# Stacks of bf16 parts written as whole rows and read back in three loads each

**Profiler page.** How to read it: one execution, slowest core, us unless ns; L and a number is a source line. 1 busy time by engine, 2 the same in 40 slices (tenths; PEclk the granted TensorE clock), 3 DMA queues, 4 the chain that set the end, 5 groups by cost and what they waited for, 6 DMA issues and landing times. The chain is left out here.

```text
span 1921.7 us, 25786 instructions
## 1 busy us (share of the span) xinstructions
PE 1386.2 (72%) x9552; PEld 944.8 (49%) x9552; DVE 990.5 (52%) x3125; ACT 607.6 (32%) x1513; POOL 413.7 (22%) x281
## 2 busy tenths in 40 slices
PE   0006438698878976898869877897779876985697
PEld 0005326455655564655645566455555555554445
DVE  3742055456636652655546653666355654665271
ACT  0002203155214613253315522352315431450243
POOL 3751422031204021311203110401212120410000
PEclk9997558579775987599757977598858976796689
DMA  2625017201440018001620136001900153000500
GB/s 115 162 75 93 2 35 130 41 2 29 100 86 3 10 42 164 3 1 28 136 53 2 28 71 116 3 10 38 157 15 1 28 119 68 2 20 10 84 1 10
DMA packets 51229, 100.62 MB, mean 52 GB/s; under 512 B 15098, under 2 KB 37415, under 8 KB 50256
## 3 DMA queue, kind: packets, MB, share of 16 engines
q1 hardware_dynamic: 45188, 89.46, 22.8%
q0 software_dynamic: 4608, 4.66, 0.9%
q10 hardware_dynamic: 1300, 4.70, 0.6%
HBM read 70.50 MB, written 27.32 MB: 51 GB/s over the span
## 5 line engine op out<-in xcount | busy, mean ns | idle before, releaser
L1302 DVE TENSOR_REDUCE mxh<-ps 105x1 f32<-105x263 f32 x960 | 357.3, 423 | 311.8 <-PE ps L799 305.4
L799 PE MATMUL ps<-sk,sa 112*105 112x263 bf16 x960 | 296.8, 393 | 110.5 <-DMA sk<-part_d 86.8
L1014 ACT ACTIVATE pT<-ps 105x263 f32<-105x263 f32 x960 | 306.5, 397 | 191.8 <-PE ps L824 189.2
L799 PEld LDWEIGHTS ps<-sk,sa 112*105 112x105 bf16 x960 | 136.4, 161 | 253.0 <-issue 126.4
L824 PE MATMUL ps<-sa,sk 115*105 115x263 bf16 x960 | 229.4, 313 | 12.5 <-ACT pT L1014 6.8
L651 PE MATMUL ps<-yT_nd,w_s 96*128 96x263 f32 (+3 forms) x640 | 200.6, 477 | 7.6 <-issue 3.7
L641 PE MATMUL ps<-ident,xn 105*96 105x105 f32 x160 | 27.0, 329 | 213.1 <-PEq L1346 179.1
L824 PEld LDWEIGHTS ps<-sa,sk 115*105 115x105 bf16 x960 | 123.0, 136 | 89.8 <-ACT pT L1014 79.3
L651 PEld LDWEIGHTS ps<-yT_nd,w_s 96*128 96x128 f32 (+3 forms) x640 | 140.0, 226 | 50.0 <-issue 18.5
L838 PE MATMUL ps<-pT,va 105*32 105x263 f32 x1920 | 139.0, 409 | 5.2 <-ACT pT L1014 5.2
L1168 DVE TENSOR_REDUCE top<-ps 105x12 f32<-105x768 f32 x80 | 76.4, 955 | 122.2 <-PE ps L676 120.5
(11 more groups left out here) (158 smaller groups left out, 1819.5 us busy)
## 6 DMA issues: line engine op xcount, KB each, us to landing
pq<-part_d SPq DMA_DIRECT2D x56, 197.2 KB, 6.1
pk<-part_d SPq DMA_DIRECT2D x56, 197.2 KB, 7.2
sa<-part_d SPq DMA_DIRECT2D x56, 197.2 KB, 5.8
sk<-part_d SPq DMA_DIRECT2D x56, 197.2 KB, 6.1
part_d<-work SPq DMA_DIRECT2D x48, 197.2 KB, 5.8
fk_nd<-prob_row SPq DMA_DIRECT2D x8, 861.3 KB, 5.2
part_d<-gT_w SPq DMA_DIRECT2D x24, 197.2 KB, 5.2
part_d<-pT SPq DMA_DIRECT2D x24, 197.2 KB, 7.4
```

Of the source, the lines that this page charges most:

```text
L799: pe.matmul(ps[0:TP, a_bank["s1", item], 0:n], sa[0:SK, h, cols(t)], sk[0:SK, h, W2C * half:W2C * half + n], start=True, stop=True).then_i ...
L1014: act.activation(pT[:, n % 2, i % GH, W2C * half:W2C * (half + 1)], ps[0:TP, a_bank["s2", 2 * i + half], 0:W2C], ACT.Exp, scale=DH ** -0.5 ...
L1302: dve.tensor_reduce(mxh[:, h, t, half:half + 1], ps[0:TP, a_bank["s1", item], 0:W2C - half], AX.X, ALU.max).then_inc(q["s1_free"], 1)
```

**Timings so far.**

| | us |
|---|---|
| median of 3 runs | 1913.67 |
| lowest, highest | 1904.64, 1925.94 |
| profiled execution, its own time | 1923.42 |
| its span in the trace | 1921.7 |
| PE busy | 1386.2 (72%) |
| PEld busy | 944.8 (49%) |
| DVE busy | 990.5 (52%) |
| ACT busy | 607.6 (32%) |
| POOL busy | 413.7 (22%) |

**Reference program.**

```python
q = split_heads(x @ Wq)                      # linear attention
data_dash = jnp.einsum('bhsd,md->bhsm', data_normalizer * data, proj)
...
stab = jnp.max(data_dash, axis=-1, keepdims=True)
return ratio * (jnp.exp(data_dash - diag - stab) + EPS)
...
qkv = x_qkv.reshape(B, N, 3, NUM_HEADS, HEAD_DIM).transpose(2, 0, 3, 1, 4)   # mixture block
attn = jax.nn.softmax(jnp.einsum('bhqd,bhkd->bhqk', q, k) * scale, axis=-1)
x_attn = jnp.einsum('bhqk,bhkd->bhqd', attn, v)
```

**Modification.** The seven pairs of parts are put in another order. In DRAM the parts of a stack now lie one behind the other as rows of one tensor (for `sk` part 0 is written twice, so that part 2 can be followed by part 0). A stack is read back in three loads of 48, 32 and 32 partitions, all behind one wait for all stores of this stack; before it was read in seven loads of 16 partitions, each behind the wait for its own part. The counts of the waits follow.

```diff
--- before.py
+++ after.py
@@ -22,9 +22,13 @@
 CH = 96
 NPART = 3
 
-PART_A = (0, 0, 0, 1, 1, 1, 2)
-PART_B = (0, 1, 2, 0, 1, 2, 0)
+PART_A = (0, 1, 2, 0, 1, 0, 1)
+PART_B = (1, 2, 0, 2, 0, 0, 1)
 BLOCKS = len(PART_A)
+ROWS_A, ROWS_B = (0, 1, 2), (0, 1, 2, 0)
+READS_A = ((0, 3, 0), (3, 2, 0), (5, 2, 0))
+READS_B = ((0, 3, 1), (3, 2, 2), (5, 2, 0))
+READS = 3
 SK = BLOCKS * DH
 ONES_FROM = 96
 E = 4
@@ -161,7 +165,10 @@
         sorted_x = nc.dram_tensor("sorted_x", [B * N, C], F32).ap()
         score_row = nc.dram_tensor("score_row", [B, 1, N], F32).ap()
         prob_row = nc.dram_tensor("prob_row", [1, E * K], F32).ap()
-        part_d = [nc.dram_tensor(f"part_d{i}", [NPART, C, KP], BF16).ap() for i in range(4)]
+        part_rows = (ROWS_A, ROWS_A, ROWS_A, ROWS_B)
+        part_reads = (READS_A, READS_A, READS_A, READS_B)
+        part_d = [nc.dram_tensor(f"part_d{i}", [2, DH * len(r), H // 2 * KP], BF16).ap()
+                  for i, r in enumerate(part_rows)]
 
 
         ident = sb("ident", [128, 128])
@@ -451,7 +458,7 @@
                  "prob_out prob_in ym chain kept hi_b mid_b lo_b stack_b ones neg_parts neg_in s1_ready "
                  "s1_free s2_ready s2_free p_used pv_free res stored").split()
         q = {n: sem("q_" + n) for n in names}
-        away_sem = [[sem(f"q_away{i}{k}") for k in range(NPART)] for i in range(4)]
+        away_sem = [sem(f"q_away{i}") for i in range(4)]
         split = part + part_b
         ready = [sem(f"q_ps_ready{i}") for i in range(len(FIRST_BANK))]
         free = [sem(f"q_ps_free{i}") for i in range(len(FIRST_BANK))]
@@ -527,18 +534,20 @@
 
                         sp.wait_ge(q[signal], count)
                         src = split[i]
-                        sp.dma_start(part_d[i][part].rearrange("(g p) c -> p g c", g=2),
-                                     src[:, part, :, :]).then_inc(away_sem[i][part], 16)
-
-                    def back(i, part):
-
-                        sp.wait_ge(away_sem[i][part], 16)
-                        dst, order = ((pq, PART_A), (pk, PART_A), (sa, PART_A), (sk, PART_B))[i]
-                        for r, k in enumerate(order):
+                        for r, k in enumerate(part_rows[i]):
                             if k == part:
-                                sp.dma_start(dst[DH * r:DH * (r + 1), :, :].rearrange("d (g h) c -> d g (h c)", g=2),
-                                             part_d[i][part].rearrange("(g d h) c -> d g (h c)", g=2, d=DH)).then_inc(
-                                    q[("stack_q", "stack_k", "stack_b", "stack_b")[i]], 16)
+                                sp.dma_start(
+                                    part_d[i][:, DH * r:DH * (r + 1), :].rearrange("g d (h c) -> (d h) g c", c=KP),
+                                    src[:, part, :, :]).then_inc(away_sem[i], 16)
+
+                    def back(i):
+
+                        sp.wait_ge(away_sem[i], 16 * len(part_rows[i]))
+                        for r, m, lo in part_reads[i]:
+                            sp.dma_start((pq, pk, sa, sk)[i][DH * r:DH * (r + m), :, :].rearrange(
+                                "p (g h) c -> p g (h c)", g=2),
+                                part_d[i][:, DH * lo:DH * (lo + m), :].rearrange("g p c -> p g c")).then_inc(
+                                q[("stack_q", "stack_k", "stack_b", "stack_b")[i]], 16)
 
                     def pass_a():
                         yield 0
@@ -549,17 +558,13 @@
                         yield AT["k0"]
                         away(0, 0, "sq", 2)
                         away(0, 1, "mid", 2)
-                        back(0, 0)
                         away(0, 2, "lo", 2)
+                        back(0)
                         yield AT["v"]
                         away(1, 0, "sq", 4)
-                        back(0, 1)
                         away(1, 1, "mid", 4)
-                        back(0, 2)
-                        back(1, 0)
                         away(1, 2, "lo", 4)
-                        back(1, 1)
-                        back(1, 2)
+                        back(1)
                         yield AT["shift"]
                         taken(sp, "shift")
                         for i, dst in enumerate((pq, pk)):
@@ -587,17 +592,13 @@
                         if d is not None:
 
                             sp.wait_ge(q["stored"], 16)
-                        back(2, 0)
                         away(2, 2, "lo_b", 2)
+                        back(2)
                         yield EARLY + 6
                         away(3, 0, "hi_b", 4)
-                        back(2, 1)
                         away(3, 1, "mid_b", 4)
-                        back(2, 2)
-                        back(3, 0)
                         away(3, 2, "lo_b", 4)
-                        back(3, 1)
-                        back(3, 2)
+                        back(3)
                         for g in range(NG):
                             yield PRE + ROWS_AT[g]
 
@@ -714,7 +715,7 @@
                                 if f"{pre}{t}" == GUESTS[0] and with_b:
                                     taken(pe, "g3")
                                 if t == 0:
-                                    pe.wait_ge(q[("stack_q", "stack_k")[i]], 16 * BLOCKS)
+                                    pe.wait_ge(q[("stack_q", "stack_k")[i]], 16 * READS)
                                 features(f"{pre}{t}", src, SK, t)
 
                         yield AT["shift"]
@@ -862,7 +863,7 @@
                             yield PRE + step
                             if step == 0:
                                 taken(pe, "g1")
-                                pe.wait_ge(q["stack_b"], 16 * BLOCKS * 2)
+                                pe.wait_ge(q["stack_b"], 16 * READS * 2)
                             if step == HIDDEN_END:
                                 taken(pe, HIDDEN[-1])
                             if step < NS:
@@ -1027,8 +1028,7 @@
                             yield HIDDEN_AT[name]
                             if f == 0:
 
-                                for sem_ in away_sem[2]:
-                                    act.wait_ge(sem_, 16)
+                                act.wait_ge(away_sem[2], 16 * len(ROWS_A))
                                 act.wait_ge(q["lo_b"], 4)
                             out_of(name, split2(gT[:, f, :]), halves(name, 128), ACT.Gelu)
```

**Outcome.** Run time went up by 1.1%.

The changed kernel takes 1942.76 us (median of 4 runs, 1939.52 to 1943.53); beside it the kernel before takes 1918.06 us (median of 4 runs, 1904.64 to 1925.94). The ratio is 1.0113 with a 95% interval of 1.0072 to 1.0154: slower by a little over 1%. The profiled executions are 1943.53 us with a span of 1941.8 us, and before 1923.42 us with 1921.7 us. Mean granted clock: 0.778 after, 0.781 before.

A forecast was written before the change was run, and what follows sets the result against it. The prediction took a chain of stores and loads on one DMA queue as the bound. From 1913.67 us, plus 32 us lost overlap, minus 27 us from cheaper wide loads, it forecast about 1919 us, range 1880 to 1955 us.

The forecast's parts named there:

- What bounds the kernel: Stores and loads chained on one DMA queue; TensorE's first attention product waits for the second stack, 86.8 us over eight rounds.
- two effects: Loss from loads no longer running during later stores, 32 us in eight rounds; gain from cheaper wide loads, 27 us.
- the likeliest case: Whole kernel: time within 1% of before, given chance 0.36.
- the loss of 4 us a round from loads that come later: After the last store: seven blocks follow instead of four, 0.94 us each, plus one more store; 32 us in eight rounds.
- The gain of 3.4 us a round from cheaper wide loads: Critical pair's 14 blocks: loads into 48 or 32 partitions a quarter cheaper, 0.94 to about 0.7 us each; 27 us in eight.
- the narrow price: Loads of 16 partitions before the change: 0.94 us for each 197.2 KB block at 215 GB/s.
- the busy mixed stretch at 215 GB/s: Around TensorE's wait for the second stack, from 1590 us on: the 16 DMA engines taken as full at 215 GB/s.
- the strongest way to a slower kernel: Wide loads go no faster and the other half's query and key stacks lose overlap too: about 1950 us.

**Why the prediction was right or wrong.**

The main cause of the measured outcome, 1.0113 times the time before: SyncE issues all these transfers in program order, and the change makes it wait, for each of the four stacks of a round, until the store that it issued last has landed, with nothing queued behind that store. The 16 DMA engines work off what is queued and then run dry. From the first store of a round to the first attention matmul they were dry for 12.7 us instead of 5.9 (6.8 more) and busy for 39.3 us instead of 43.3 (4.0 less), which leaves 2.8 us a round. Over the seven full rounds that is about 20 us, and the spans of the profiled executions differ by 20.1 us. Of the 6.8 us, 1.8 lie before the first load of a round, which now has to wait until all three parts are made and stored; 3.2 between it and the first store of the mixture attention's pair of stacks, and 1.8 from there on. With the wide loads kept and only the order changed, so that both stacks' stores are issued before the first such wait, the dry time fell to 8.3 us (behind the first load from 8.9 to 3.0 us) and the kernel ran at 0.9964 times the time before (0.9934 to 0.9993). Nothing else of the change has to be undone to lose the loss.

Point by point:

- What bounds the kernel, the chain of stores and loads on one queue that ends in TensorE's wait for the second key stack, was right: this wait grew by 24.7 us, from 86.8 to 111.5 us, in profiled executions whose spans differ by 20.1 us. (That the medians, 1918.06 and 1942.76 us, also differ by 24.7 us is a coincidence.)
- That two effects oppose each other was right, and so were their signs. The forecast was 1919 us, no real change, with a range of 1880 to 1955 us; the result is 1942.76 us. The time lies inside the range, but the likeliest case was another: the change is slower, by 0.7 to 1.5%.
- The term that failed is the loss of 4 us a round from loads that come later. It was sized as three more blocks of 16 partitions and one more store behind the last store, that is, as transfers that move to the end of the chain. The runs show idle engine time instead: 6.8 us more a round. I had looked only at the pair of stacks for which TensorE waits, the mixture attention's queries and keys. From the first store of that pair on, the dry time grew by 1.8 us; the other 5.0 us arose before it, with the linear attention's pair (1.8 of them before its first load), whose loads then still stood in the queue ahead of the second pair's stores. With the change in the first pair alone the kernel took 1935.40 us, with it in the second pair alone 1935.51 us, against 1930.57 us for the kernel before: neither pair alone makes the loss, and how it divides between them these small differences don't show.
- The gain of 3.4 us a round from cheaper wide loads came close in number (4.0 us measured), in part by luck. It was worked out for the 14 blocks of the second pair alone, and the 4.0 us are the net saving over the 28 blocks of both pairs, with the extra store in it, so a block gave back less than forecast. With the second pair alone changed, the busy time of the seven full rounds did not fall (43.5 us against 43.3); in the last round, where that pair is alone, it fell from 24.9 to 20.7 us. The reason was half right. I worked the narrow price from the busy mixed stretch at 215 GB/s. Narrow loads by themselves went at 120 to 137 GB/s and wide ones at 174 to 215 GB/s; with the stores between them the same narrow transfers took 43.3 us of engine time a round, in a row 50.1 to 51.2 us. With narrow loads behind the same late waits the kernel took 1.0569 times the time before, with wide ones 1.0113, so the width saved most of what the waits cost.
- Named as the strongest way to a slower kernel was that wide loads go no faster and the first pair pays as well, 1950 us. The first pair did pay; that wide loads go no faster did not come true (39.3 us of busy time instead of 43.3). That 1942.76 us lies near those 1950 us is therefore no proof of that way.
- In the last round, which has only the second pair of stacks, the balance tips the other way: 4.9 us less busy, 3.7 us more dry, 1.2 us shorter. A look at that round alone, on which part of the forecast rested, could not show the loss.

The Trainium skill says, in "DMA: Bandwidth & Descriptors", section "Anatomy of one DMA — SWDGE (gpsimd) path", that DMA engines don't wait on semaphores and that any such wait happens on the sequencer that issues. The section is about the GpSimd path; the traces agree for SyncE's queue: between the last store and its landing nothing more was issued, 8.4 us in one round (941.4 to 949.88 us), and the engines, busy at first, ran out of work in it (a share of 0.04 from 949 to 950 us).

**What to carry to other kernels.**

When several waits on one issuing engine are merged into one, ask at each wait what is still in the queue behind the awaited transfer; if nothing is, the DMA engines can run dry before the wait ends (about 2 us each time here), and later transfers are pushed back even when nobody waits for the stack at hand. Put independent stores ahead of such a wait before merging anything: here that turned 1.0113 times the time before into 0.9964, with the same transfers. And judge a wider transfer by the order in which it will run, since the narrow loads here were cheap among stores and dear in a row.

**What the runs showed of the hardware that was not expected.**

The same 28 loads and 12 stores a round took 43.3 us of DMA engine time with the loads among the stores, and 50.1 to 51.2 us with each stack's or each half's loads in a row. In a row, loads into 16 partitions went at 120 to 137 GB/s with a DMA share near 1.0, while loads into 32 and 48 partitions went at 174 to 215 GB/s at 0.95 to 1.04, so a full share does not mean that bytes move at the best rate; the wide loads took 39.3 to 40.0 us in each of three orders. The Trainium skill, in "SBUF — State Buffer", section "Door 1: The DMA port swizzle (why `[64,N]` ≈ `[32,N]`)", lists 104 GB/s for partitions 0 to 15 and 189 GB/s for 0 to 31 at 1 MiB, by the number of ports that they reach. The rates here, 120 to 137 and 174 to 215 GB/s, lie in that order, the narrow ones a little above the page's; the transfers here are smaller (197.2 to 591.8 KB) and lie on other partitions too. That the ports are the reason was not tested, nor was why the stores hide it.
